# A graph network kernel: one more tile of source rows off GpSimd's gathers, and another order of the first steps

## What was changed

Two tiles of each body are now loaded without GpSimd: the last of step (5, 2), by SyncE, and the last of step (6, 3), by ScalarE, whose DMA issues stand behind its activations, one each and two behind the last. The tiles are short: 104 of the 128 places hold edges, the edges behind them move up, and the 24 empty rows of single are cleared once. Row numbers are read twelve at a time, at even positions of a step by ScalarE. SyncE reads the block numbers once a body (12 of them) instead of once a group. In the first steps TensorE transposes a plain step's rows at the end of the step before, the clears of the counting half of sums go from VectorE to GpSimd, the staging buffers of the table's stores are taken in another order, ScalarE's wait for the sortedness flag stands before its eleventh copy instead of its first, and one_hot moves ahead in the first steps.

```diff
@@ -41,8 +42,17 @@
 LEAD = 2
 RING = 7
 PLAIN = RING
-SINGLE = (BODY - 1, SLOTS - 1, TILES - 1)
-SINGLE_ROWS = 12
+SP_TILES = ((5, 2),)
+ACT_TILE = (6, 3)
+SINGLES = SP_TILES + (ACT_TILE,)
+SHORT = SINGLES
+SHORT_ROWS = 104
+ACT_TILE_ROWS = SHORT_ROWS
+SP_PARTS = (None, None) + tuple((0, r, min(r + 12, SHORT_ROWS)) for r in range(0, SHORT_ROWS, 12)) + (None, None, None)
+PLACE_AT = (2 * BODY - 3,)
+ACT_FROM, ACT_ROWS = 2, 6
+AHEAD = 12
+BEYOND = AHEAD
 
 EARLY = 3
 
...
@@ -107,10 +116,11 @@
                      .rearrange("p (k f) -> p k f", f=F) for w in range(QUADS)]
         if first:
             in_x1 = [t["x1_t"][:, r * 4 * F2:(r + 1) * 4 * F2].rearrange("p (w f) -> p w f", f=F2) for r in range(5)]
-            s_stage = in_x1[0:3] + s_stage[0:2] + s_stage[4:5] + s_stage[2:4] + in_x1[3:5]
+            s_stage = s_stage[4:5] + s_stage[0:4] + in_x1
         turn_ps = [pre_ps[:, m % 2, 0:2].rearrange("p h (c e) -> p (h c) e", e=P) for m in range(2)]
-        stores_of = lambda r: 16 * len(range(r, STORES, len(s_stage)))
-        log_stages, msg_stages, hot_stage = ((3, 4), (6, 7), 5) if first else ((0, 1), (2, 3), 4)
+        place = lambda c: (c if c < len(s_stage) else c - len(in_x1)) if first else c % len(s_stage)
+        stores_of = lambda r, c=STORES: 16 * sum(place(e) == r for e in range(c))
+        log_stages, msg_stages, hot_stage = ((1, 2), (3, 4), 0) if first else ((0, 1), (2, 3), 4)
         x = t["x_t"] if first else t["x1_t"]
         hot_rows = [slice(0, WIN), slice(FE, P)]
         fea_rows = [slice(WIN, P), slice(0, FE)]
...
@@ -300,58 +313,63 @@
                 for c in range(stored, STORES):
                     store_s(c)
 
...
+            def load_list(blk, i, arrived):
+                tile = 2 * (SINGLES[i][1] * TILES + TILES - 1)
+                sp.dma_start(sp_src[:, i, :], d["ends"][bass.ds(blk * P, P), tile:tile + 1].rearrange("p c -> c p")
+                             ).then_inc(arrived, 16)
+
+            def load_rows(i, lo, hi):
+                at_row = nc.values_load_multi_w_load_instructions(
+                    sp_src[:, i, lo:hi], engines=[ENG.SP], min_val=0, max_val=NPAD - 1,
+                    skip_runtime_bounds_check_because="sources are rows of the table")[1]
+                for p, r in zip(range(lo, hi), at_row):
+                    sp.dma_start(single[p:p + 1, i, :], s_dram[bass.ds(r, 1), :]).then_inc(singles_in, 16)
+
+            def place_singles(i, b):
+                k, j = SP_TILES[i]
+                sp.wait_ge(singles_in, b * (16 * len(SP_TILES) * SHORT_ROWS) + (i + 1) * (16 * SHORT_ROWS))
+                sp.sem_inc(passed, 1)
+                done(sp, s_soft, group_no(b, k), j, RING)
+                sp.sem_inc(passed, 1)
+                sp.dma_start(pre[:, slot(k, j), TILES - 1, :], single[:, i, :]).then_inc(single_in, 16)
+
+            def place_act(b):
+                k, j = ACT_TILE
+                sp.wait_ge(act_rows_in, b * (16 * ACT_TILE_ROWS))
+                sp.sem_inc(passed, 1)
+                sp.wait_ge(s_soft[(j - RING) % SLOTS], b * BODY + (k - BODY))
+                sp.sem_inc(passed, 1)
+                sp.dma_start(pre[:, slot(k, j), TILES - 1, :], single[:, len(SP_TILES), :]).then_inc(act_single_in, 16)
+
+            def singles(b, half, blks):
                 if half == 0:
...
+                    if not isinstance(b, int):
+                        place_act(b)
+                    load_list(blks[6], 1, act_list_in)
+                    load_list(blks[5], 0, list_in)
+                if half == 2:
+                    sp.wait_ge(list_in, b * 16 + 16)
                     sp.sem_inc(passed, 1)
                     if isinstance(b, int):
                         for r in range(len(s_stage)):
...
+                            sp.wait_ge(s_out[r], stores_of(r))
                     else:
                         sp.wait_ge(single_in, b * 16)
                         sp.sem_inc(passed, 1)
...
+                if SP_PARTS[half]:
+                    load_rows(*SP_PARTS[half])
+                if half == PLACE_AT[0]:
+                    place_singles(0, b)
+
+            of_body = []
 
             def one(b, k):
                 g = group_no(b, k)
...
+                if k == 0:
+                    of_body[:] = blocks(b)
+                blk, blk_next = of_body[k:k + 2]
+                if k == 1:
+                    load_blocks(at + (g + (BODY - 1)) * ROW)
                 for j in range(0, SLOTS, 2):
                     done(sp, s_prod, g, j, 3)
                     sp.sem_inc(passed, 1)
...
@@ -364,24 +382,26 @@
                         if not isinstance(b, int) or k + 1 >= EARLY:
                             load_ends(blk_next, (k + 1) % BODY)
                             load_base(at + (g + 1) * ROW, (k + 1) % BODY)
-                    singles(b, 2 * k + j // 2)
+                    singles(b, 2 * k + j // 2, of_body)
 
             turns(sp, bodies, one)
             groups = bodies * BODY
             sp.wait_ge(ends_in[0], bodies * 16 + 16)
             sp.wait_ge(base_in[0], bodies * 16 + 16)
-            sp.wait_ge(sp_tab_in, groups * 16 + 16)
+            sp.wait_ge(sp_tab_in, bodies * 16 + 16)
+            sp.wait_ge(list_in, bodies * 16)
             sp.sem_inc(passed, 1)
+            place_act(bodies)
 
         @block.gpsimd
         def _(pool):
             if first:
                 nc.gpsimd.memset(fast_rows[:], 0).then_inc(cleared, 1)
-                nc.gpsimd.iota(gen_rows[:, :, 0], [[1, GROUPS]], base=0, channel_multiplier=0).then_inc(gen_ready, 1)
-                nc.gpsimd.iota(gen_rows[:, :, 1:ROW], [[0, GROUPS], [0, GPAIRS]], base=0, channel_multiplier=WIN
-                               ).then_inc(gen_ready, 1)
                 pool.wait_ge(cleared, 1)
                 nc.gpsimd.iota(fast_rows[:, 0:GROUPS, 0], [[1, GROUPS]], base=0, channel_multiplier=0
+                               ).then_inc(cleared, 1)
+                nc.gpsimd.iota(gen_rows[:, :, 0], [[1, GROUPS]], base=0, channel_multiplier=0).then_inc(cleared, 1)
+                nc.gpsimd.iota(gen_rows[:, :, 1:ROW], [[0, GROUPS], [0, GPAIRS]], base=0, channel_multiplier=WIN
                                ).then_inc(cleared, 1)
                 nc.gpsimd.iota(t["lane"][:], [[1, WIN]], base=0, channel_multiplier=0,
                                allow_small_or_imprecise_dtypes=True).then_inc(iotas, 1)
...
@@ -431,11 +451,15 @@
                             gather(plain_rows, F, k, j)
                         continue
                     if isinstance(b, int) and SLOTS * k + j == PLAIN:
+                        if first:
+                            for c in range(4):
+                                cols = slice(c * (NPAD // 4), (c + 1) * (NPAD // 4))
+                                nc.gpsimd.memset(t["sums"][:, 1, cols], 0.0).then_inc(zeroed, 1)
                         for r in range(len(s_stage)):
-                            pool.wait_ge(s_out[r], 16 * len(range(r, STORES, len(s_stage))))
+                            pool.wait_ge(s_out[r], stores_of(r))
                     done(pool, s_soft, g, j, RING)
                     pool.sem_inc(passed, 1)
-                    gather(s_dram, F2, k, j, TILES - ((k, j) == SINGLE[0:2]))
+                    gather(s_dram, F2, k, j, TILES - ((k, j) in SINGLES))
 
             for k in range(BODY):
                 one(0, k)
...
@@ -539,17 +563,18 @@
 
             def one(b, k):
                 for j in range(SLOTS):
-                    if plain(b, k, j):
-                        turn(SLOTS * k + j)
-                    else:
+                    if not plain(b, k, j):
                         product(b, k, j)
                     if at := back(b, k, j, 3):
                         window_sum(at[0], at[2])
                     dst_rows(*ahead(group_no(b, k), j))
                     if plain(b, k, j):
                         product(b, k, j)
+                        if SLOTS * k + j + 1 < PLAIN:
+                            turn(SLOTS * k + j + 1)
             for j in range(LEAD):
                 dst_rows(0, j)
+            turn(0)
             turns(pe, bodies, one)
             groups = bodies * BODY
             for j in range(1, SLOTS):
...
@@ -569,15 +594,16 @@
 
             def stage_double(i):
                 c = i // 2
-                r = c % len(s_stage)
+                r = place(c)
                 act.wait_ge(tables_done, i + 1)
-                if c >= len(s_stage) and i % 2 == 0:
-                    act.wait_ge(s_out[r], 16 * (c // len(s_stage)))
+                if stores_of(r, c) and i % 2 == 0:
+                    act.wait_ge(s_out[r], stores_of(r, c))
                 nc.scalar.copy(s_stage[r][:, i % 2 * 2:i % 2 * 2 + 2, :], table_ps[:, i % 4]).then_inc(s_copied, 1)
 
             if first:
-                act.wait_ge(flagged, 1)
                 for i in range(DOUBLES):
+                    if i == 10:
+                        act.wait_ge(flagged, 1)
```

(167 more changed lines are left out.)

## The computation

```python
def _cgconv(x, src, dst, edge_attr, Wf, bf, Ws, bs, gamma, beta, rmean, rvar):
    z = jnp.concatenate([x[dst], x[src], edge_attr], axis=-1)
    msg = jax.nn.sigmoid(z @ Wf + bf) * jax.nn.softplus(z @ Ws + bs)
    n = x.shape[0]
    summed = jax.ops.segment_sum(msg, dst, num_segments=n)
    cnt = jax.ops.segment_sum(jnp.ones((dst.shape[0],), x.dtype), dst, num_segments=n)
    out = summed / jnp.maximum(cnt, 1.0)[:, None]
    out = (out - rmean) * jax.lax.rsqrt(rvar + BN_EPS) * gamma + beta
    return out + x

src, dst = (edge_index[0], edge_index[1])
x1 = _cgconv(x, src, dst, edge_attr, Wf1, bf1, Ws1, bs1, gamma1, beta1, rmean1, rvar1)
x2 = _cgconv(x1, src, dst, edge_attr, Wf2, bf2, Ws2, bs2, gamma2, beta2, rmean2, rvar2)
return _layernorm(x + x2, axis=-1)
```

## The kernel as it stood

| | |
|---|---|
| median of three runs | 2086.69 us |
| the profiled execution | 2093.36 us, span 2091.6 us |
| busy: TensorE, VectorE, ScalarE, GpSimd | 1543.3 (74%), 1747.3 (84%), 1618.3 (77%), 1485.4 (71%) us |
| mean granted TensorE clock | 0.938 |
| 300 to 600 us: VectorE, ScalarE, GpSimd busy | 255.90, 234.91, 226.96 of 300 us |
| ScalarE's wait for VectorE's pre, L609 from L798 | 268.3 us, 335 times |
| GpSimd's wait for VectorE's soft_ps, L402 from L802 | 42.5 us, 42 times |

### Its profile

The page is one execution under the profiler, slowest core; times in us unless marked ns, Lnnn a source line. Parts: engine busy times, 40 slices in busy tenths (PEclk is TensorE's granted clock), DMA queues, the critical chain, the costliest instruction groups (busy, mean ns, idle before and its releaser), DMA issues. The chain is left out here.

```text
span 2091.6 us, 41078 instructions
## 1 busy us (share of the span) xinstructions
PE 1543.3 (74%) x8321; PEld 1266.7 (61%) x8321; DVE 1747.3 (84%) x3574; ACT 1618.3 (77%) x3692; POOL 1485.4 (71%) x1575
## 2 busy tenths in 40 slices
PE   7777777777777777777487777777777777777773
PEld 6666666656565666565466566566666555665662
DVE  5799988879888888898638999798888887987887
ACT  5599887878878778787456888787787877877884
POOL 6577777777777777777266777777777777777770
PEclk9999999999999999999799999999999998998995
DMA  8355555555555555555474555555555555555542
GB/s 291 116 166 162 169 170 158 158 161 166 162 158 161 164 161 158 161 168 159 137 228 147 171 167 168 152 168 158 170 158 159 167 159 159 163 165 156 160 148 62
DMA packets 168890, 339.48 MB, mean 162 GB/s; under 512 B 62702, under 2 KB 93030, under 8 KB 168643
## 3 DMA queue, kind: packets, MB, share of 16 engines
q0 software_dynamic: 73824, 200.29, 31.8%
q1 hardware_dynamic: 93298, 135.27, 20.3%
q10 hardware_dynamic: 1522, 1.72, 0.3%
HBM read 315.49 MB, written 19.81 MB: 160 GB/s over the span
## 5 line engine op out<-in xcount | busy, mean ns | idle before, releaser
L402 POOL DMA_INDIRECT pre<-s_rows,ends x1498 | 1421.4, 949 | 486.8 <-issue 444.6
L516 PE MATMUL pre_ps<-rhs,lhs 128*128 128x256 f32 x3136 | 834.6, 409 | 451.9 <-DVE lhs L774 451.3
L516 PEld LDWEIGHTS pre_ps<-rhs,lhs 128*128 128x128 f32 x3136 | 593.5, 199 | 670.3 <-DVE lhs L774 429.9
L798 DVE TENSOR_TENSOR pre<-pre_ps,pre 128x1024 f32<-128x1024 f32 x378 | 460.7, 1219 | 60.1 <-DMA pre<-s_rows,ends 59.8
L609 ACT ACTIVATE logs<-pre 128x512 f32<-128x512 f32 x392 | 246.9, 630 | 311.0 <-DVE pre L798 268.3
L531 PEld LDWEIGHTS sum_ps<-hot,msg 128*128 128x128 f32 x3136 | 433.4, 201 | 56.3 <-issue 25.9
L774 DVE SCALAR_TENSOR_TENSOR lhs<-lhs,base_f,sum_ps 64x256 f32<-64x256 int32 x784 | 374.0, 477 | 107.2 <-issue 47.2
L531 PE MATMUL sum_ps<-hot,msg 128*128 128x64 f32 x3136 | 413.2, 277 | 30.2 <-DVE sums L817 20.0
L603 ACT COPY rhs<-dst_ps 64x256 f32<-64x256 f32 x792 | 290.6, 367 | 64.6 <-issue 27.2
L809 DVE TENSOR_TENSOR msg<-soft_ps,logs 128x512 f32<-128x512 f32 x392 | 271.1, 692 | 13.3
L802 DVE SCALAR_TENSOR_TENSOR soft_ps<-soft_ps,pre 128x512 f32<-128x512 f32 x392 | 270.5, 690 | 1.1 <-ACT soft_ps L616 1.0
(11 more groups left out here) (92 smaller groups left out, 571.4 us busy)
## 6 DMA issues: line engine op xcount, KB each, us to landing
lhs<-dge_and_destination_cols SPq DMA_DIRECT2D x196, 512.0 KB
single<-s_rows SPq DMA_DIRECT2D x1792, 1.0 KB
pre<-s_rows,ends POOLq DMA_INDIRECT x1498, 2.7
s_rows<-logs SPq DMA_DIRECT2D x8, 512.0 KB, 7.1
s_rows<-x_t SPq DMA_DIRECT2D x7, 512.0 KB, 12.2
s_rows<-msg SPq DMA_DIRECT2D x6, 512.0 KB, 6.1
x_rows<-pre SPq DMA_DIRECT2D x12, 256.0 KB
out<-y_out SPq DMA_DIRECT2D x12, 256.0 KB, 2.3
```

What stands on the lines that cost most here:

```text
L402: nc.gpsimd.indirect_dma_start(pre[:, slot(k, j), i, 0:width], None, rows, bass.IndirectOffsetOnAxis(ap=ends[:, k, j * TILES + i, 0:1], ax ...
L516: ins = nc.tensor.matmul(pre_ps[:, j % 2, i, :], lhs[:, j // 2, edges], rhs[:, j, i // 2, :], start=True, stop=not plain(b, k, j))
L798: nc.vector.tensor_tensor(rows, pre_ps[:, j % 2], rows, ALU.add).then_inc(s_pre[j], 1)
```

## Measured

The kernel now needs 0.93% less time.

The kernel after took 2067.56 us (median of six runs, 2066.15 to 2068.26) and the kernel before 2086.55 us (median of six, 2085.0 to 2089.58). The ratio is 0.9907, with a 95% interval of 0.9894 to 0.992, so the change takes off 19.0 us.

What follows compares the result with a forecast made beforehand. The prediction took GpSimd's gathers, 1.25 us apart without a gap, to set the steady pace. It summed 2086.7 - 17.5 (gathers) - 8 (first steps) + 3 (ScalarE) = 2064 us, 8 times in 10 between 2045 and 2094.

Steps and rivals of the forecast that it cites:

- 3 us off for ScalarE: ScalarE's queue, steady part: reads and rows mostly hidden behind activations, a few microseconds off the gain, +3 in the sum.
- way to the slower side: ScalarE's queue, 18 steps a body: half a microsecond more each, about 2145 us; chance of slower 0.18.
- ScalarE's earlier start: First steps, both layers: with transposing one step ahead and four clears moved to GpSimd, to bring back 5 to 10 us.
- 8 for the first steps: First steps of both layers, where GpSimd stops for soft_ps: 5 to 10 us back, entered as 8 us of gain.
- main term: Steady part: 14 gathers fewer on GpSimd, 1.25 us each and on the path, 17.5 us of gain.

## Afterwards

### Why the prediction was right, and which of its terms were off

**The main cause is the 14 gathers that GpSimd no longer makes.** A gather is one indirect DMA that fetches the 128 source rows of a tile. In the steady part GpSimd makes one every 1.25 us, 0.95 busy and 0.30 of issue, before and after. With the tile of step (6, 3) given back to it, the kernel took 2082.7 us. With the same tile loaded by nobody, on the same chip, it took 2067.9 us, and the kernel after 2067.6: 14.8 to 15.1 us for the 14 gathers. With the two tiles and the rarer table read alone, and the first steps as they were, the kernel took 2071.3 us, 17.0 below the kernel before on the same chip. The prediction counted 14 x 1.25 = 17.5 us.

The Trainium skill says on its page "Trainium Kernel Development and Optimization", under "Key Constraints", that DMAs issued from several queues share the same 16 DMA engines, so that issuing from several "only saves the sequencer's issue time". By that rule nothing but issue time could be gained here. The traces agree: the DMA engines' share from 300 to 600 us is 0.53 before and after, and the gain is near that of the gathers no longer issued, 1.25 us each.

**ScalarE's rows cost nothing.** The prediction took 3 us off for ScalarE. With its reads and issues left out, and the tile not loaded at all, the kernel took 2067.9 us, the same. On one chip, 713 steady gathers of the first layer took 891.5 us without the rows and 891.4 and 891.6 us in two kernels with them. A row's issue is 214 ns on ScalarE's queue and a read of the row numbers 788 ns (median), and the activations of about 0.6 us run on beside the issues. The view by source of the kernel after, ScalarE's row issues and its reads (duration ns min/median/max):

```profile
L655 ACTq DMA_DIRECT2D single<-s_rows x1456: 213/214/491, 64.3 to 1980.5; - x182
...
L648 ACTq TENSOR_LOAD <-sp_src x126: 717/788/967, 61.4 to 1973.0; - x126
```

A stretch of its timeline shows the pairs, an activation and the issue behind it:

```profile
613.21 0.63 ACT L667 ACTIVATE logs<-logs 128x512 f32<-128x512 f32 x1
613.34 0.21 ACTq L655 DMA_DIRECT2D single<-s_rows  x1
613.75 0.58 ACT L670 ACTIVATE soft_ps<-logs 128x512 f32<-128x512 f32 x1
613.75 0.61 ACTq L655 DMA_DIRECT2D single<-s_rows  x2
```

The issues start and end while an activation runs. What isn't hidden, the reads above all, came out of ScalarE's wait for VectorE, which is 197.6 us in the kernel after and 255.6 in the one without rows (on one chip it is 189.1 with the rows, in the kernel with the old staging order, and 255.6 without). The prediction's way to the slower side, that the queue would hide neither reads nor rows and the kernel end near 2145 us, didn't come.

**The first steps brought some 3.5 us instead of 8, and that sum hides two large terms.** The prediction expected 5 to 10 us here, from transposing one step ahead, the clears on GpSimd and an earlier start of ScalarE. With the staging order of the table's stores put back, and the early transposes, the clears on GpSimd and the early one_hot kept, the kernel took 2056.3 us. So these three, which separate that kernel from the 2071.3 us one, are worth 15.0 us together. The new staging order, with the flag's wait moved, costs 11.2 us against the kernel after and 11.5 us against the kernel without rows on the same chip. How the 15.0 us divide among the three wasn't tried. The two profiled spans are also 15.0 us apart, with 8.8 us of it up to the last gather of the first layer. The clears are moved in the first layer only, so the 6 us behind it are put down to the early transposes and one_hot.

The step of the prediction that was wrong is "ScalarE's earlier start", counted as a gain; the staging order, which came with it, has no term in the sum. The copies do begin earlier, at 8.4 us against 9.0, but each staging buffer is used once before the last three stores use some of them again. Before, the last copies took buffers whose stores began at 10.1 us. After, they take buffers whose stores begin at 28.2 us, behind the five others and behind SyncE's reading of the plan, and ScalarE waits 11.2 us for the first of them to land. The last copies end at 41.7 us instead of 31.9, TensorE's first transposes follow them, and the first table gather is 9.6 us later.

**The sum.** By the medians of one chip it is 2088.3 - 17.0 - 15.0 + 11.5 = 2067.8 us: the gathers with the rarer table read, the three changes to the first steps, and the staging order. The 20.5 us there are 19.0 us beside the kernel after, and either gain lies inside the other's interval. The prediction's terms were 17.5 us of gain for the gathers, 8 for the first steps and 3 of loss for ScalarE's rows. The runs give 17.0, 3.5 and 0. So the forecast of 2064 us was right in its main term, and it came as near as 3.6 us in part by luck: 4.5 us too much gain in the first steps were offset by 3 us of a loss that didn't come, and inside the first steps 15.0 us of gain met 11 us of a loss that the prediction didn't have. Its range, 2045 to 2094, held the time.

What stays open: whether the once-a-body table read is worth anything by itself, and why giving the tile back costs 14.8 us by medians and not 17.5. The 17.4 us between the two profiled spans don't settle it, since the profiled execution of the kernel with the tile given back is 2.6 us above its median. Single runs of that kernel spread over 3.4 us.

### What to carry to other kernels

Where one engine's queue issues without a gap, count its instructions and multiply: here 15 to 17 of the 17.5 us so counted came back. That can go on only until the next engine is as slow; the 45.0 us that VectorE still waits for gathers are, as an estimate, what more of the same could give. Issue work could be put on a compute engine's queue at no cost here, where each issue (0.21 us) is shorter than the activation that it stands behind (0.6 us) and the engine had waits to give up. When buffers are used again at the end of a burst of stores, let the last ones take the buffers that were stored first; judge an order by its last wait and not by its first copy.

### What the runs showed that I had not expected

The read of twelve row numbers took ScalarE's queue 788 ns and SyncE's 944 ns (medians of 126 each, in the kernel after), and ScalarE's issue of a row was 214 ns against SyncE's 228. In the kernel before and in the one with the tiles alone, four gathers in the second layer's first steps took 1.13 us instead of 0.95, each behind a wait for soft_ps or at the start of a step. In the kernels with the new first steps the stops that stood before three of them are gone. Single gathers of 1.03 to 1.21 us stand in the second layer of every kernel. The early transposes, the clears on GpSimd and the early one_hot alone would have made the faster kernel: with the old staging order it took 2056.3 us, 11 us below the kernel after.
